# Pairs of scan units summed on chip ahead of one accumulating transfer

**Profiler page.** The page is one execution under the profiler, slowest core; times in us unless marked ns, Lnnn a source line. Parts: engine busy times, 40 slices in busy tenths (PEclk is TensorE's granted clock), DMA queues, the critical chain, the costliest instruction groups (busy, mean ns, idle before and its releaser), DMA issues.

```text
span 1075.1 us, 11886 instructions
## 1 busy us (share of the span) xinstructions
PE 845.5 (79%) x3970; PEld 459.1 (43%) x3970; DVE 858.4 (80%) x1051; ACT 615.6 (57%) x919; POOL 457.1 (43%) x280
## 2 busy tenths in 40 slices
PE   5466875748389888997968798996988789988787
PEld 1232552423154344554444334553454335564243
DVE  5877786687878998778697997769798888784863
ACT  3778647996326876344456767353646766524442
POOL 0253445446444543454435634445516645461010
PEclk8688876857689899986888899997889889988799
DMA  9488788996843554674443754474624666762000
GB/s 313 157 220 217 204 202 220 256 240 164 195 89 71 127 141 94 134 174 116 107 89 68 163 132 98 106 169 97 169 49 89 135 130 139 175 146 40 1 10 30
DMA packets 57120, 147.20 MB, mean 137 GB/s; under 512 B 7938, under 2 KB 8322, under 8 KB 57060
## 3 DMA queue, kind: packets, MB, share of 16 engines
q0 software_dynamic: 18432, 67.12, 32.5%
q1 hardware_dynamic: 38628, 79.32, 23.1%
HBM read 74.96 MB, written 4.35 MB: 74 GB/s over the span
## 4 chain that ended last, share of the span: by engine, by line
DMA 30%; PE 25%; DVE 21%; issue 13%; ACT 7%; POOL 4%; POOLq 0%; DVEq 0%; SPq 0%; ACTq 0%
DMA ACC<-W 28%; PE bank L749 9%; PE bank L961 5%; DVE W L1748 4%; DVE PB L1740 3%; PE bank L977 3%; POOL W L1587 2%; DVE U L1696 2%; PE bank L778 2%; DVE HAM L1898 2%; DVE ARENA L1890 1%; DVE BST L1673 1%; PE bank L855 1%; PE bank L797 1%; PE bank L877 1%
## 5 line engine op out<-in xcount | busy, mean ns | idle before, releaser
L1587 POOL TENSOR_TENSOR W<-W,CROW 128x1024 f32<-128x1024 f32 x128 | 324.6, 2536 | 210.0 <-DVE W L1748 163.7
L1748 DVE TENSOR_TENSOR_SCAN W<-DEC,PB 128x1024 f32<-128x1024 f32 x125 | 285.8, 2286 | 7.1 <-DMA ACC<-W 2.6
L1595 POOL DMA_DIRECT2D ACC<-W x128 | 113.3, 885 | 265.6 <-DMA ACC<-W 244.6
L1740 DVE TENSOR_TENSOR PB<-DU,PB 128x1024 f32<-128x1024 f32 x128 | 156.6, 1223 | 41.4 <-PE PB L917 37.3
L1208 ACT ACTIVATE DEC<-DT,ACOL 128x511 f32<-128x511 f32 x250 | 160.4, 711 | 43.5 <-DVE W L1748 43.4
L961 PE MATMUL bank<-W,ARENA 128*128 128x512 fp8e4 x512 | 130.2, 400 | 0.0
L917 PE MATMUL PB<-BC,ID 96*128 96x512 bf16 x128 | 51.4, 430 | 58.1 <-DVE W L1748 57.9
L778 PE MATMUL bank<-IDF,ARENA 128*128 128x128 f32 x384 | 55.2, 289 | 39.8 <-DVE ARENA L1686 11.2
L1308 ACT ACTIVATE ARENA<-bank,SDQ 128x512 f32<-128x512 f32 x64 | 43.5, 686 | 62.3 <-PE bank L961 62.2
L1155 ACT ACTIVATE ARENA<-bank 128x512 f32<-128x512 f32 x56 | 32.5, 593 | 77.9 <-PE bank L797 37.3
L961 PEld LDWEIGHTS bank<-W,ARENA 128*128 128x128 bf16 x512 | 46.6, 101 | 66.1 <-issue 24.4
(11 more groups left out here) (187 smaller groups left out, 1372.8 us busy)
## 6 DMA issues: line engine op xcount, KB each, us to landing
ACC<-W POOLq DMA_DIRECT2D x128, 512.0 KB, 4.8
CROW<-c_rows SPq DMA_DIRECT2D x128, 256.0 KB, 3.7
W<-in_wffn SPq DMA_DIRECT2D x27, 512.0 KB, 7.0
X<-in_wffn SPq DMA_DIRECT2D x21, 512.0 KB, 6.3
X<-in_x SPq DMA_DIRECT2D x7, 1024.0 KB, 8.7
out_dram<-X SPq DMA_DIRECT2D x16, 256.0 KB, 2.1
X<-in_ctxT SPq DMA_DIRECT2D x4, 512.0 KB, 4.8
ARENA<-in_x SPq DMA_DIRECT2D x1, 1024.0 KB, 5.5
```

Of the source, the lines that this page charges most:

```text
L1587: pool.tensor_tensor(w, w, CROW[u % 2][:, :].unsqueeze(1).broadcast_to([P, 2, L]), ALU.mult)\
L1595: pool.dma_start(ACC[accumulator(u)][:, :, :], w, accum_op=ALU.add).then_inc(y_summed.sem, 16)
L1740: dve.tensor_tensor(into, du, rows, ALU.mult).then_inc(dbu_done.sem, 1)
L1748: dve.tensor_tensor_scan(flat(W[u % 4]), flat(decay_of(u)), flat(PB[:, u % 2:u % 2 + 2, :]), 0.0, ALU.mult, ALU.add).then_inc(scan_done.se ...
```

**Old kernel.**

| | before |
|---|---|
| median of 3 runs | 1080.6 us (1070.07 to 1393.93) |
| the profiled execution | 1076.89 us, span 1075.1 us |
| PE busy | 845.5 us (79%) |
| DVE busy | 858.4 us (80%) |
| ACT busy | 615.6 us (57%) |
| POOL busy | 457.1 us (43%) |
| accumulating transfers | 67.12 MB, 32.5% of 16 DMA engines |
| other large transfers | 79.32 MB, 23.1% of 16 DMA engines |

**Task.**

```python
def step(state, inp):                       # over 512 places
    d, b, c, u = inp
    dA = jnp.exp(d[..., None] * A)          # 512 channels x 16 states
    state = state * dA + (d * u)[..., None] * b[:, None, :]
    y = jnp.einsum('bdn,bn->bd', state, c)  # the sum over 16 states
    return (state, y)
...
y = y + D[None, :, None] * x
y = y * silu(z)
```

**Change tried.** Units 2k and 2k + 1 are treated as a pair in all four rows (`PAIRED` is 128). After its product the even unit only stays in its buffer. After the odd unit's product POOL adds the even buffer into the odd one and issues one transfer for both. The scan that overwrites an even buffer waits for the pair's sum, that of an odd buffer for the pair's transfer. The three tables hold as many units as before, at other points; of `STEP_UNITS` the first row and the end are shown.

```diff
 STEP_UNITS = [
-    [(('r', 0), 0), (('r', 1), 3), (('r', 2), 2), (('r', 3), 1), (('a', 0, 0), 3), (('a', 0, 1), 0),
-     (('a', 0, 2), 0), (('a', 0, 3), 1), (('a', 0, 4), 1), (('a', 0, 5), 0), (('a', 0, 6), 1),
+    [(('r', 0), 0), (('r', 1), 5), (('r', 2), 0), (('r', 3), 1), (('a', 0, 0), 3), (('a', 0, 1), 1),
+     (('a', 0, 2), 0), (('a', 0, 3), 0), (('a', 0, 4), 1), (('a', 0, 5), 0), (('a', 0, 6), 1),
      (('a', 1, 0), 1), (('a', 1, 1), 0), (('a', 1, 2), 1), (('a', 1, 3), 1), (('a', 1, 4), 3),
-     (('a', 1, 5), 0), (('a', 1, 6), 1), (('a', 2, 0), 0), (('a', 2, 1), 1), (('a', 2, 2), 1),
-     (('a', 2, 3), 1), (('a', 2, 4), 1), (('a', 2, 5), 1), (('a', 2, 6), 1), (('a', 3, 0), 1),
+     (('a', 1, 5), 0), (('a', 1, 6), 1), (('a', 2, 0), 1), (('a', 2, 1), 1), (('a', 2, 2), 1),
+     (('a', 2, 3), 1), (('a', 2, 4), 1), (('a', 2, 5), 0), (('a', 2, 6), 1), (('a', 3, 0), 1),
...
-    [(('t', 0), 1), (('t', 1), 0), (('t', 2), 0), (('t', 3), 0)],
+    [(('t', 0), 0), (('t', 1), 0), (('t', 2), 0), (('t', 3), 0)],
 ]
...
+PAIRED = 4 * UNITS
+
+
+def transfers(u):
+
+    return u // 2 + 1 if u < PAIRED else PAIRED // 2 + u + 1 - PAIRED
...
-        y_summed = signal("y_summed", 16 * UNITS)
+        y_summed = once("y_summed")
+        pair_added = once("pair_added")
...
                 if n == 0:
                     pool.wait_ge(*y_init.at(b, 2 * h + 2))
-                if u:
-                    pool.wait_ge(*y_summed.at(0, 16 * u))
-                pool.dma_start(ACC[accumulator(u)][:, :, :], w, accum_op=ALU.add).then_inc(y_summed.sem, 16)
+                if u < PAIRED:
+                    if n % 2 == 0:
+                        return
+                    pool.tensor_tensor(w, w, W[(u - 1) % 4][:, :, :], ALU.add).then_inc(pair_added, 1)
+                    pool.wait_ge(pair_added, u // 2 + 1)
+                if transfers(u) > 1:
+                    pool.wait_ge(y_summed, 16 * (transfers(u) - 1))
+                pool.dma_start(ACC[accumulator(u)][:, :, :], w, accum_op=ALU.add).then_inc(y_summed, 16)
...
                 if u >= 4:
-                    dve.wait_ge(*y_summed.at(0, 16 * (u - 3)))
+                    if u - 4 < PAIRED and u % 2 == 0:
+                        dve.wait_ge(pair_added, (u - 4) // 2 + 1)
+                    else:
+                        dve.wait_ge(y_summed, 16 * transfers(u - 4))
                 dve.tensor_tensor_scan(flat(W[u % 4]), flat(decay_of(u)), flat(PB[:, u % 2:u % 2 + 2, :]), 0.0,
                                        ALU.mult, ALU.add).then_inc(scan_done.sem, 1)
...
-                    dve.wait_ge(*y_summed.at(f, 16 * N * (t // 2 + 1)))
+                    dve.wait_ge(y_summed, 16 * transfers(f * UNITS + N * (t // 2 + 1) - 1))
...
-                dve.wait_ge(*y_summed.at(f))
+                dve.wait_ge(y_summed, 16 * transfers((f + 1) * UNITS - 1))
```

**Outcome.** Run time went down by 1.3%.

The changed kernel took 1060.6 us in the median (1056.68 to 1062.36, 4 runs), the kernel before 1077.07 us; the ratio is 0.9866 with a 95% interval of 0.9821 to 0.9911. The highest time of before, 1393.93 us, is a disturbed run; the median has it in, the ratio leaves it out.

A forecast was written before the change was run, and what follows sets the result against it. The prediction took the transfers' chain, at least 728 us, as hardly longer than VectorE's. Visible waits of 6 us, 13 us of first-row idle time and 3 us at the end made some 22 us off 1077 us: 1056 us, range 1034 to 1080 us.

The forecast's parts named there:

- The floor of 5.7 us a unit: Transfers run one behind the other: 128 need at least 728 us; with pairs GpSimd's 4.3 us a unit falls below that pace.
- a third of VectorE's idle time: First row, where VectorE idles 39 of 160 us: a third of that goes, 13 us, with the places moved forward.
- visible waits: Scans' waits for transfers, 2.6 us, and the second row's input load, 3.8 us: 6 us saved.
- The end: End of the kernel: about 3 us more saved.
- The sums on GpSimd: 64 sums add 163 us to GpSimd, less 57 us for issues: busy time from 457 to about 563 us.
- VectorE's own work of 858 us: VectorE's work, 858 of 1075 us, which the change was said to leave as it is.
- late buffers: Late GpSimd sums make odd units wait, a few us per pair, a fifth showing: about 1105 us; slower by over 2%, 0.08.
- spare pace: A pair costs GpSimd 8.5 us, 4.3 us a unit against the transfers' 5.7 us, so buffers come back sooner.

**Why the prediction was right in direction and some microseconds too hopeful.**

The forecast was 1056 us, 22 us off by its sum, with about even chances for a change within 2% and for a gain of more; measured were 1060.6 us, a ratio of 0.9866, which is 14.4 us off 1077 us.

**Main cause.** The first row was paced by accumulating transfers that follow one another. Before the change 143.1 us of the chain of waits, between 98.9 and 259.8 us, were such transfers, and the load of the second row's input stood behind them; with pairs 4.4 us of them are left there. Pairing the first row alone, with the old tables, took the kernel to 1064.9 us, 0.9889 of before. In the trace of the changed kernel the time from 98 us to the first row's gate fell from 197.0 to 187.6 us; with the new tables and one transfer for each unit it stayed at 198.0 us. All that the halved transfers can bring shows where the sums are left out: 1057.7 us with the old tables, 0.9831, some 18 us. Half the transfers are also half their traffic: the DMA engines' share in that stretch fell from 0.81 to 0.62. No run removes the waiting and keeps the traffic, so the two are not told apart.

**The floor of 5.7 us a unit against VectorE.** The argument said that the transfers' chain is hardly longer than VectorE's, since VectorE waited only 2.6 us for transfers, and that a gain of some 20 us, not of hundreds, would show. That held: 64 transfers fewer gave 14 us.

**The terms.** The first row was given 13 us, a third of VectorE's idle time there, beside 6 us of visible waits, 3.8 us of them at that row's end. In that stretch VectorE's idle time fell from 45.2 to 34.9 us, and the stretch as a whole by 9.4 us: these two terms were mis-sized, and partly counted the same time twice. The end was given 3 us; the last row's stretch fell by 7.6 us. Either part of the change alone shortened it in its trace, from 203.1 us to 198.6 us with pairs and the old tables and to 196.7 us with the new tables and one transfer for each unit, so whose gain it is stays open. The piece behind the last gate took 4.3 us more, at a granted clock of 0.87 instead of 0.90, a mix of the levels of 1.2 and 2.4 GHz in both; why the clock differed was not tried.

**The sums on GpSimd.** Their work was sized right: a sum takes 2.36 us where 2.54 us were assumed, and GpSimd was 550 us busy where 563 us were forecast (these figures have the issues of the accumulating transfers in them, against what was said of busy time above). The step that failed is the premise that the change leaves VectorE's own work of 858 us as it is, so that sums on GpSimd cost no time in themselves. The danger was seen in late buffers only. No late buffer shows: with the sums in, VectorE's scan no longer waits for a transfer at all. What the sums do is hold VectorE up. With the old tables and pairs in all rows the kernel took 1073.1 us, and 1057.7 us when the sums were left out, each transfer then carrying the odd unit alone: 15.4 us, while VectorE's busy time went from 870.7 to 854.2 us. With the new tables the same comparison gave 1060.6 against 1057.2 us, and 864.6 against 854.3 us. That the new tables keep this price small was not part of the argument: that the total came out within 5 us is in part luck.

A rule of the Trainium skill fits these rows: its page "SBUF — State Buffer", section "Who interferes with whom", says that a VectorE instruction with two inputs in SBUF contends with a GpSimd instruction that reads SBUF, that one in a two-port mode contends with GpSimd as well, and that the one that starts second waits until the other is done. The trace agrees: a two-input operation of 0.68 us that began 0.4 us into a sum took 2.84 us, and at most 0.69 us where there are no sums, while the scan, which reads its second input from `PB` in PSUM, stayed at 2.286 us in every kernel. It isn't the sums alone: the operation in front of it was held to 2.54 us by one of GpSimd's products, with the sums and without them. With the new tables and one transfer for each unit, without any sum, VectorE was busy for 864.2 us, as long as in the changed kernel.

**The new places.** They were expected to turn spare pace into time in the first row. They do something else: with one transfer a unit they are worth 0.3%, not told from nothing (0.9935 to 1.0006). With pairs in all rows, new places in the first row alone gave 1070.7 us (0.9951), and new places in the later rows alone 1061.2 us (0.9863). What they do is make room for the sums in the later rows: under the old tables pairing the later rows too took the ratio from 0.9889 to 0.9992, under the new ones from 0.9844 to 0.9866. In the middle stretch, from the first row's gate to the third row's, the sums add 9.0 us to VectorE's work and 9.3 us to the time under the old places; under the new ones 5.3 us (412.4 to 417.6) and 1.6 us (488.8 to 490.4).

The sum of the holds does not tell: with new places in the later rows alone VectorE was busy for 869.9 us, hardly less than the 870.7 us of the slow combination, and yet the kernel was 12 us faster. Where a hold falls counts. Added up over the VectorE instructions that ran longer than others of their form while a sum was running, the holds in the middle stretch are 4.6 us with the old tables and 4.3 us with the old tables in the later rows, the two slow kernels; they are 0.7 us with the new tables and 0.8 us with the new ones in the later rows, the two fast ones. In the first row they are 6.3 to 8.4 us in all four. The rest of the 9.0 us fell beside GpSimd's products, which stand at other times when there are sums. How some 4 us of holds become 10 to 13 us of the median is not shown, and single traces of this stretch scatter: with pairs in the first row alone and the new tables it took 496.1 us without a sum in it.

**What the pairs of the later rows bring.** Nothing that shows: with the new places and pairs in the first row alone the kernel took 1058.7 us (0.9844), against 1060.6 us (0.9866) with pairs everywhere. Yet before the change another 153.1 us of transfers stood on the chain in those rows: a place on the chain is no price.

**What to carry to other kernels.**

When a serial chain of transfers holds much of the chain of waits, look how long the next chain is before pricing its removal: here VectorE's waits and a third of its idle time in one row gave the right order of size, 14 us out of 300 us of transfers on the chain. Work moved to GpSimd is not free because GpSimd idles: price what it holds up on VectorE, and use it in the stage that needs it, here the first row alone. A change and a new order that comes with it should be run apart; here pairs in all rows were worth 0.1% and the new order 0.3%, neither told from nothing, both together 1.3%, and pairs in one row with no new order 1.1%.

**What was not expected of the hardware.**

GpSimd's own product of the same shape has a shorter median with half the transfers, 2.362 us against 2.650 us. First the kernel before, then the changed one (shortest, median, longest, ns):

```profile
L1587 POOL TENSOR_TENSOR W<-W,CROW x128: 2331/2650/2684, 53.5 to 971.2; 128x1024 f32<-128x1024 f32 x128
```

```profile
L1596 POOL TENSOR_TENSOR W<-W,CROW x128: 2337/2362/2672, 52.8 to 957.9; 128x1024 f32<-128x1024 f32 x128
```

The product isn't slower beside a transfer. The record of a product that stands right behind an issue begins while that issue is still running, as in these rows of the kernel before (start us, us), and is 0.3 us longer for it:

```profile
518.23 2.36 POOL L1587 TENSOR_TENSOR W<-W,CROW 128x1024 f32<-128x1024 f32 x1 [0.16 <-DVE W L1748]
523.57 0.88 POOL L1595 DMA_DIRECT2D ACC<-W  x1 [2.98 <-DMA ACC<-W]
524.18 2.65 POOL L1587 TENSOR_TENSOR W<-W,CROW 128x1024 f32<-128x1024 f32 x1
```

Before, some 76 of the 128 products stand so, with a median of 2.66 us; after, 38. Those that stand free take 2.35 to 2.36 us in both kernels.

Runs of one kernel differ by more than the parts told apart here: ten runs with pairs in all rows and new places in the first row alone lay between 1060.3 and 1075.7 us. So single traces place the time, and the medians and ratios decide.
